# A decoder layer on eight cores: another order of the input projection's chunks, shared small steps in the first layer norm, and later issue of some inputs

## The diff under test

The chunks' order becomes dt, two B/C, z0, z1, two B/C, z2, z3, and then eight slots of two x chunks and one or two z chunks; the last slot is x14, x15, z14, z15. All x and z units get their low part on VectorE (the first four of them had it on GpSimd). The first layer norm takes the statistics of both halves and then one logarithm, one exponential and one chain of four small VectorE operations for both; the second half is turned first. Five inputs (tri, below, norm_w, b_out, the mask) move from the ScalarE and GpSimd queues to the SyncE queue behind the fourth weight piece. VectorE and GpSimd wait only for `par` where they waited for `par` and `norm_w`.

```diff
@@ def stream_plan():
-    bc = [("dt", 0)] + [("bc", c) for c in range(NBC)]
-    slots.append(("bc", bc, bc))
+    front = [[("dt", 0), ("bc", 0), ("bc", 1), ("z", 0), ("z", 1)], [("bc", 2), ("bc", 3), ("z", 2), ("z", 3)]]
+    for i, units in enumerate(front):
+        slots.append((("bc", i), units, units))
+    z = 4
     for g in range(NG):
-        kinds = {NG - 2: "xx", NG - 1: "zz"}.get(g, "xz")
-        pairs = {"xx": (g, g + 1), "zz": (g - 1, g), "xz": (g, g)}[kinds]
-        units = [(kind, GJ * i + j) for kind, i in zip(kinds, pairs) for j in range(GJ)]
+        units = [("x", GJ * g + j) for j in range(GJ)] + [("z", z + j) for j in range(1 + g % 2)]
+        z += 1 + g % 2
         slots.append((("in", g), units, units))
...
-    if _u[0] in ("x", "z") and _u[1] >= GJ:
+    if _u[0] in ("x", "z"):
         LO_ENGINE[_u] = "dve"
@@ sync
+                if n == NRAW:
+                    sp.dma_start(tri[:], d["tri"]).then_inc(rows_in, 16)
+                    sp.dma_start(below[:], d["below"]).then_inc(rows_in, 16)
+                    sp.dma_start(norm_w[:], d["norm_w"]).then_inc(rows_in, 16)
+                    sp.dma_start(b_out[:], d["b_out"].to_broadcast([T, DM])).then_inc(rows_in, 16)
+                    sp.dma_start(mask_raw[:]...).then_inc(mask_in, 16)
                 load_piece(n)
@@ tensor
+            turn_norm(1)
             turn_norm(0)
-            keep_busy(2, banks[2])
-            turn_norm(1)
-            keep_busy(5, banks[2])
+            keep_busy(6, banks[2])
             pe.wait_ge(ln_lo, NB)
@@ scalar
-            root(0)
+            act.wait_ge(ln_dve, 2 * NB + 1)
+            act.activation(ln_log[:, 0:NB], first_var, ACT.Ln).then_inc(ln_act, 1)
+            act.wait_ge(ln_act, 1)
+            act.activation(ln_r[:, 0:NB], ln_log[:, 0:NB], ACT.Exp, scale=-0.5).then_inc(ln_act, 1)
             split_hi("start", 0, 1)
-            root(1)
             normed(0)
-            split_hi("start", 1, 2)
-            for b in range(NB):
-                norm_hi(b)
-            split_hi("start", 2)
+            norm_hi(1)
+            norm_hi(0)
+            split_hi("start", 1)
...
+            for slot in [("bc", 1)] + [("in", g) for g in range(NG)]:
+                pending = len(units_of(slot, HI_ENGINE, "act"))
+                if slot == ("in", NG - 1):
                     decays(0)
                     decays(1)
+                for j, c in enumerate(SLOT_CHUNKS[slot]):
                     drain(c)
                     while v < len(CONVS) and CONVS[v] <= c - 3:
                         silu_of(v)
                         v += 1
+                    split_hi(slot, j, j + 1 if c < SLOT_CHUNKS[slot][-1] else pending)
+            for v in range(v, len(CONVS)):
+                silu_of(v)
@@ vector
-            moments(0)
-            dve.wait_ge(par_in, 32)
-            dve.tensor_tensor(bias[:], ...).then_inc(const_dve, 1)
-            moments(1)
-            better(0)
-            better(1)
-            normed(1)
+            for b in range(NB):
+                dve.wait_ge(x_in[b], 16)
+                dve.bn_stats(ln_stats[:, b, :], x[:, b, :]).then_inc(ln_dve, 1)
+            for b in range(NB):
+                dve.wait_ge(ln_dve, b + 1)
+                dve.bn_aggr(ln_mv[:, b, :], ln_stats[:, b, :]).then_inc(ln_dve, 1)
+            ... # variance + eps, then four small operations over [:, 0:NB]
+            normed(1)
+            dve.wait_ge(par_in, 16)
+            dve.tensor_tensor(bias[:], ...).then_inc(const_dve, 1)
+            norm_lo(1)
+            norm_lo(0)
...
+            split("start")                     # low parts of z0, z1, ahead of dt's softplus
...
             convolve(0, 2)
-            split("bc")
-            convolve(2)
+            split(("bc", 0))
+            convolve(2)
+            split(("bc", 1))
             for g in range(NG):
-                for unit in SLOTS[SLOT_NO[("in", g)]][1]:
-                    if unit[0] == "x" and unit[1] % GJ == 0:
-                        convolve(CONVS.index(CHUNK_NO[unit]))
-                if g < NG - 1:
-                    split(("in", g))
+                convolve(NBC + GJ * g)
+                split(("in", g))
```

More of the change, by code:

```diff
@@ L121 @@
 PLACE = {u: i for i, u in enumerate(PARTED)}
+NSTART = len(SLOTS[1][1])
 def split_slots():
@@ L128, in split_slots @@
     for i, u in enumerate(PARTED):
-        s = used_in[PARTED[i - NRING]] + 1 if i >= NRING else (0 if i < 1 + NBC else 1)
+        s = used_in[PARTED[i - NRING]] + 1 if i >= NRING else (0 if i < NSTART else 1)
         piece = INDEX[u] // PIECE - NRAW
@@ L164 @@
 LAST_IN = {bank: max(c for c in range(NCH) if PROJ_BANKS[c % len(PROJ_BANKS)] == bank) for bank in PROJ_BANKS}
+SLOT_CHUNKS = {name: [CHUNK_NO[u] for u in used] for name, _, used in SLOTS if name[0] in ("bc", "in")}
 CONVS = [c for c, u in enumerate(CHUNKS) if u[0] in ("bc", "x")]
@@ L314, in build @@
     mean_sq, part = spare[:, 0, :], spare[:, 1:3, :]
+    first_var, first_part, first_near = (banks[0][0:T, 480 + NB * n:480 + NB * (n + 1)] for n in range(3))
     def ln_spare(m, n):
@@ L329, in build @@
     ln_xn_dve = sem("ln_xn_dve")
+    ln_turned_first = [sem(f"ln_turned_first{b}") for b in range(NB)]
     c_hi_done, c_lo_done = sem("c_hi_done"), sem("c_lo_done")
@@ L372, in gu_bank, with wait_turned @@
         return banks[2 + c % GU_BANKS]
+    def wait_turned(eng, m):
+        if m < NB:
+            eng.wait_ge(ln_turned_first[m], 1)
+        else:
+            eng.wait_ge(ln_turned, m - NB + 1)
     def wait_normed(eng, m):
@@ L471, in pool_norms @@
         return sum(1 if m in SHARED else 2 for m in range(n))
+    LN_FIRST = 9
     def ln_steps(m, n):
         before, i = m // NB * NB, m % NB
+        if before == 0:
+            return LN_FIRST
         if before == NB:
-            return 7 * before + (3 * (i + 1) if n == 3 else 3 * NB + 4 * (i + 1))
-        return 7 * m + n
+            return LN_FIRST + (3 * (i + 1) if n == 3 else 3 * NB + 4 * (i + 1))
+        return LN_FIRST + 7 * (m - NB) + n
     with ctx, late, nc.Block() as block:
@@ L509, in _ @@
                     sp.dma_start(rank[:], d["rank"]).then_inc(router_in, 16)
+                if n == NRAW:
[3 more added lines that the diff above has]
+                    sp.dma_start(b_out[:], d["b_out"].to_broadcast([T, DM])).then_inc(rows_in, 16)
+                    sp.dma_start(mask_raw[:].rearrange("t (b s) -> t b s", b=NB), d["mask"].to_broadcast([T, NB, S])).then_inc(mask_in, 16)
                 load_piece(n)
@@ L534, in turn_norm @@
                     ins = pe.transpose(view[:, k, :], xn[:, m % NB, k * P:(k + 1) * P], ident[0:T, 0:T])
-                ins.then_inc(ln_turned, 1)
+                ins.then_inc(ln_turned_first[m] if m < NB else ln_turned, 1)
             def keys(p, s):
@@ L611, in _ @@
             ins.then_inc(u_turned, 1)
-            for c in range(2, 1 + NBC):
+            for c in range(2, SLOT_CHUNKS[("in", 0)][0]):
                 project(c)
@@ L682, in _ @@
                     pe.wait_ge(cb_out, 4)
-                    pe.wait_ge(rows_in, 48)
+                    pe.wait_ge(rows_in, 64)
                     segments(0)
-                for j in range(4):
-                    if g == NG - 1 and j == 3:
+                for c in SLOT_CHUNKS[("in", g)]:
+                    if c == NCH - 1:
                         turn_x(0)
-                    project(1 + NBC + 4 * g + j)
+                    project(c)
                 if 1 <= g <= 4:
@@ L910, in root @@
                 act.activation(ln_log[:, m:m + 1], ln_spare(m, 0), ACT.Ln).then_inc(ln_act, 1)
-                act.wait_ge(ln_act, 2 * m + 1)
+                act.wait_ge(ln_act, 2 * (m - NB) + 3)
                 act.activation(ln_r[:, m:m + 1], ln_log[:, m:m + 1], ACT.Exp, scale=-0.5).then_inc(ln_act, 1)
@@ L916, in normed @@
                 if m >= NB:
-                    act.wait_ge(ln_turned, m - NB + 1)
+                    wait_turned(act, m - NB)
                 act.activation(xn[:, m % NB, :], x[:, m % NB, :], ACT.Identity, bias=ln_shift[:, m:m + 1],
@@ L921, in norm_hi @@
             def norm_hi(m):
-                act.wait_ge(ln_turned, m + 1)
+                wait_turned(act, m)
                 act.activation(xt_hi[:, :, tok(m % NB)], ln_bank(m), ACT.Copy).then_inc(ln_hi, 1)
@@ L940, in _ @@
             act.dma_start(ident[:], d["ident"]).then_inc(ident_in, 16)
-            act.dma_start(norm_w[:], d["norm_w"]).then_inc(par_in, 16)
             act.dma_start(a_log[:], d["a_log"].to_broadcast([T, HEADS])).then_inc(tok_in, 16)
@@ L988, in _ @@
             act.wait_ge(taps_made, TAPS_STEPS)
-            split_hi("bc", 0, 1)
-            drain(1)
+            split_hi(("bc", 0), 0, 1)
             act.wait_ge(u_turned, 1)
             act.activation(u[:].rearrange("t b h -> t (b h)"), banks[2][0:T, 0:NB * HEADS], ACT.Copy).then_inc(u_out, 1)
-            split_hi("bc", 1, 2)
-            drain(2)
-            split_hi("bc", 2, 3)
```

(73 more changed lines are left out.)

## What the kernel has to compute

```python
# x: (16, 112, 512) f32; ctx_1024: (16, 375, 256); three pre-norm blocks with residuals
...
x = x + mixer(_layernorm(x))            # state-space mixer, below
x = x + cross_attention(_layernorm(x), ctx)
x = x + mixture_of_experts(_layernorm(x))
...
# mixer: D_SSM = 2048, 8 groups of 4 heads, K = 4
zxbcdt = (hidden_states @ W_in + b_in) * mup_vector      # 512 -> 4640
z = zxbcdt[..., :D_SSM]                                   # 16 chunks of 128 columns
xBC = zxbcdt[..., D_SSM:D_SSM + CONV_DIM]                 # 16 x chunks, 4 B/C chunks
dt = zxbcdt[..., D_SSM + CONV_DIM:]                       # 1 chunk (32 columns)
xBC = silu(causal_conv4(xBC) + conv_b)                    # x, B and C only, not z
dt = softplus(dt + dt_bias)
...                                                       # scan over time
y = y * silu(z)                                           # then group norm, W_out
```

## The kernel as it stood

| what | before |
|---|---|
| time, median of 3 runs | 410.14 us (409.73 to 410.75) |
| the profiled execution: time, span of the slowest core | 409.18 us, 406.2 us |
| TensorE busy over the span | 390.1 us (96%) |
| 9 to 18 us: TensorE, VectorE busy; granted clock | 4.76 us, 6.25 us; 0.71 |
| 24 to 34 us: TensorE, VectorE busy; granted clock | 7.42 us, 7.60 us; 0.96 |
| 34 to 76 us: TensorE, VectorE, ScalarE busy; granted clock | 42.00 us, 40.53 us, 31.18 us; 0.93 |
| 76 to 89 us: TensorE, VectorE, ScalarE busy | 11.46 us, 6.95 us, 10.14 us |
| 150 us to the end: TensorE busy | 250.86 us of 256.20 |

### One profiled run, no edit

One profiled execution on the slowest core, in us unless ns is written; L12 is line 12 of the kernel. 1 busy time (PEld: TensorE's weight loads), 2 busy tenths in 40 slices (PEclk: granted clock), 3 DMA queues, 4 the chain that ended last, 5 costly groups with the idle time before them and its releaser, 6 DMA issues.

```text
span 406.2 us, 7833 instructions; the slowest of 8 cores (403.4 to 406.2 us)
## 1 busy us (share of the span) xinstructions
PE 390.1 (96%) x2768; PEld 343.6 (85%) x2768; DVE 272.4 (67%) x670; ACT 235.7 (58%) x561; POOL 129.6 (32%) x142
## 2 busy tenths in 40 slices
PE   6697999989999999999999999999999999999996
PEld 6697999955555798899999999799999999999994
DVE  2559999858877664654545547748986867776752
ACT  2487776766464575766657668256564646464630
POOL 3765201026471365677457577120000000000000
PEclk9696999999999999999999999999999999999999
DMA  7863679202222845142132224123876666667301
GB/s 168 269 204 92 173 208 246 73 0 81 79 77 77 227 136 151 34 152 82 54 106 80 77 80 126 31 81 86 230 224 197 199 182 208 195 196 193 119 0 45
DMA packets 11621, 53.19 MB, mean 131 GB/s; under 512 B 1792, under 2 KB 2576, under 8 KB 11584
## 3 DMA queue, kind: packets, MB, share of 16 engines
q1 hardware_dynamic: 10832, 52.05, 44.3%
q0 software_dynamic: 192, 0.41, 0.7%
q10 hardware_dynamic: 560, 0.24, 0.2%
HBM read 52.24 MB, written 0.46 MB: 130 GB/s over the span
## 4 chain that ended last, share of the span: by engine, by line
PE 87%; DVE 5%; ACT 4%; DMA 2%; issue 1%; ACTq 0%; POOL 0%; DVEq 0%
PE bank L186 24%; PE bank L187 23%; PE bank L188 23%; PE bank L676 7%; PE bank L764 2%; PE bank L624 2%; DMA norm_w<-in_norm_w_dram 2%; PE bank L650 1%; PE bank L698 1%; PE bank L662 1%; PE bank L523 1%; ACT w_hi L905 1%; DVE conv L1386 1%; PE bank L534 1%; PE bank L636 1%
## 5 line engine op out<-in xcount | busy, mean ns | idle before, releaser
L186 PE MATMUL bank<-xt,w_hi 128*128 128x224 f32 x476 | 133.9, 281 | 3.6 <-DVE conv L1386 2.6
L187 PE MATMUL bank<-xt,w_hi 128*128 128x224 f32 x476 | 132.5, 278 | 0.0
L188 PE MATMUL bank<-xt,w_lo 128*128 128x224 f32 x476 | 132.0, 277 | 0.0
L905 ACT ACTIVATE w_hi<-w_raw 128x512 fp32r<-128x512 f32 x176 | 101.4, 622 | 4.3 <-DMA w_raw<-in_w_dram 4.3
L186 PEld LDWEIGHTS bank<-xt,w_hi 128*128 128x128 f32 x476 | 93.0, 195 | 7.4 <-issue 4.7
L187 PEld LDWEIGHTS bank<-xt,w_hi 128*128 128x128 f32 x476 | 93.0, 195 | 1.7 <-issue 0.2
L188 PEld LDWEIGHTS bank<-xt,w_lo 128*128 128x128 f32 x476 | 93.1, 196 | 0.0
L1178 POOL TENSOR_TENSOR w_lo<-w_raw,w_hi 128x512 fp32r<-128x512 f32 x59 | 74.9, 1290 | 50.8 <-ACT w_hi L905 50.6
L1310 DVE TENSOR_TENSOR w_lo<-w_raw,w_hi 128x512 fp32r<-128x512 f32 x117 | 76.5, 708 | 1.7 <-ACT w_hi L905 1.7
L1147 ACT ACTIVATE silu<-bank 128x224 f32<-128x224 f32 x33 | 11.8, 357 | 53.0 <-PE bank L188 53.0
L1673 DVE TENSOR_TENSOR scaled<-silu,scale 128x224 f32<-128x224 f32 (+3 forms) x41 | 15.9, 389 | 27.7 <-ACT silu L1147 27.6
(11 more groups left out here) (191 smaller groups left out, 754.1 us busy)
## 6 DMA issues: line engine op xcount, KB each, us to landing
w_raw<-in_w_dram SPq DMA_DIRECT2D x63, 768.0 KB, 4.9
w_raw<-in_w_dram SPq DMA_DIRECT2D x3, 256.0 KB, 10.1
c_raw<-in_ctx_t_dram SPq DMA_DIRECT2D x2, 376.0 KB, 7.0
x<-in_x_dram SPq DMA_DIRECT2D x2, 224.0 KB, 4.0
out_dram<-x SPq DMA_DIRECT2D x2, 224.0 KB, 2.5
b_out<-in_b_out_dram POOLq DMA_DIRECT2D x1, 224.0 KB, 11.3
par<-in_par_dram ACTq DMA_DIRECT2D x1, 148.0 KB, 3.5
mask_raw<-in_mask_dram POOLq DMA_DIRECT2D x1, 82.0 KB, 12.1
```

The lines of the kernel that those rows point to most:

```text
L186: pe.matmul(out, w_hi, x_hi, start=start, stop=False)
L187: pe.matmul(out, w_hi, x_lo, start=False, stop=False)
L188: return pe.matmul(out, w_lo, x_hi, start=False, stop=stop)
L905: act.activation(hi(unit), raw(unit), ACT.Copy).then_inc(hi_done["act"], 1)
```

## A guess before measuring

VectorE was taken to limit the 10 us on offer: 5 (start) + 5.4 (projection) - 2 (convolution waits) - 1 (end) = 7.4, perhaps 0.6 from full clock: 8 us, so 402.1 us, range 399 to 405.5.

## On the chip

The edit saved 1.5% of the run time.

The changed kernel took 404.3 us (median of 4 runs, 403.51 to 406.09) beside 409.94 us for the kernel before (409.56 to 410.75): ratio 0.9846, 95% interval 0.9817 to 0.9875. It is faster by 5.6 us. In a later comparison it took 401.48 us against 408.78. Some runs of the later comparisons were disturbed by more than 15 us and are left out of every median here, as they are of the ratios.

What follows compares the result with a forecast made beforehand.

Steps and rivals of the forecast that it cites:

- The start gives 5 us, because VectorE no longer waits for norm_w: Layer norm start: VectorE's 3.83 us wait for norm_w goes; first chunk near 12.5 us instead of 17.70, 5 us gained.
- What binds next is the dt weights: Start, after both halves' small steps near 7.6 us: dt weights (ScalarE got them at 8.74) bind, then the normalised first half.
- The stop of 2.6 us for the third B/C chunk's convolution goes, and with it 2.8 us of half speed: Projection: z chunks between B/C chunks remove TensorE's 2.6 us wait and about 2.8 us of half-speed matmuls, 5.4 us together.
- VectorE then makes TensorE wait 2 us again: Later projection: VectorE needs about 12 us per two slots against TensorE's some 11, so TensorE waits for convolutions, 2 us in all.
- The end of the stage loses 1 us: Projection's end: x14 and x15 drain behind two decays with table loads, their convolutions and SiLUs before the next: 1 us lost.
- A start at full clock gives 0.6 us: Start of the kernel: running at full clock perhaps adds 0.6 us, taking the sum from 7.4 to 8 us.
- What is gained reaches the end: From 150 us on TensorE is busy almost throughout, so whatever the start and the projection gain reaches the end.

## Afterwards

### Why the prediction was right: the start carried it, and two of its terms were off in opposite directions

The main cause of the gain is that small inputs left the first transfers, and that nothing waits for them there: with the late inputs alone, and the layer norm and the chunks as before, the kernel took 403.32 us against 409.12, 5.8 us less. Whether the move or the dropped wait carries more of this is not shown, since no run has one without the other. The whole change gave 7.3 us in the comparison in which it was measured beside its parts (401.48 against 408.78), and 5.6 us in the first measurement (404.3 against 409.94). The prediction was 402.1 us, 8 us less than before; its terms follow one by one, with means of the eight cores unless a core is named.

- **The start gives 5 us, because VectorE no longer waits for norm_w.** Right in size: the first chunk begins at 12.8 us instead of 17.6 (means of the eight cores). VectorE stood 3.83 us for 8 KB (norm_w, on a semaphore shared with the parameters) that took 7.2 us to land. But this wait was only part of it. With the shared layer norm alone, which also takes it away from the statistics, the first chunk began at 13.2 us, but the time was 405.23 us. Two things held the kernel up then, on the core read: ScalarE took the fourth weight unit only at 16.72 us, where it took it at 13.95 us once the small transfers were out of the way as well; and GpSimd, which still waited for norm_w until 8.51 us, made its first low part so late that TensorE stood 1.88 us for it. With the late inputs alone the first chunk began at 12.8 us and the last one ended 1.6 us earlier (74.4 against 76.0). The prediction left these effects of the late inputs unpriced. The Trainium skill, DMA: Bandwidth & Descriptors, section Issuing engines are not separate DMA queues, says that transfers started from different engines run on the same 16 DMA engines and interleave; this case agrees: with inputs started from ScalarE's and GpSimd's queues in front, that fourth unit of SyncE's came 2.77 us later (16.72 against 13.95 us).
- **What binds next is the dt weights.** Missed on the slowest core, and in the first traced execution on six more. On the slowest they came at 7.33 us instead of 8.74, ahead of the normalising at 8.09 us; what TensorE waited for was VectorE's normalising of the second half, 1.64 us long there. Only on core 0 did they bind: they came at 9.62 us, and TensorE waited 1.1 us more for the half that ScalarE normalises behind them (in the second execution 0.2 to 0.7 us, on three cores).
- **The stop of 2.6 us for the third B/C chunk's convolution goes, and with it 2.8 us of half speed.** Both went: with the start changed and the order left alone the stop was 2.6 to 2.9 us on seven cores, with the order changed too it was 1.0 us at most, and behind the first chunk no core fell to half clock before the last one ended. The half speed was over-sized: before, core 2 showed it for some 6 us, but the same stop left full clock on four of the eight cores. Those waited for convolutions 3.1 to 3.8 us in all, the cores at half speed only 2.6 or 2.7. The chunks took 60.6 to 61.5 us on the four, 61.3 us on a core where half speed was shorter, and 63.3 to 63.5 us on the other three, of which 0.9 us fell in a first chunk at half speed. So behind the stop half speed cost some 1.5 us on three cores (an estimate from these figures) and nothing that shows on five. The prediction read it from the slowest core alone, one of the three.
- **VectorE then makes TensorE wait 2 us again.** Over-sized. VectorE was busy 9.9 of 10 us in 34 to 44 us, and TensorE still waited for a convolution once at most, for 1.0 us at most, on every core of both executions of the change. This error and the last one cancel, which is luck: the chunks took 58.8 us instead of 62.0, 3.2 us less, where 3.4 was predicted (58.4 us in the second execution; in the first, cores 0 to 3 ran about 15 us of them at a granted clock of 0.81).
- **The end of the stage loses 1 us.** Right in mechanism, under-sized: from the last chunk to the first output projection it takes 10.3 us instead of 8.1, 2.2 us lost. VectorE works in order, and x15, drained at 72.00 us behind two table loads, has its convolution ahead of the first mixing, so TensorE stands 2.65 us. On the three cores that stay at full clock this costs 1.3 us, near the 1 us of the prediction. On the other five the granted clock then falls to half, so that four matmuls of the scan take 2.56 us on the slowest core instead of 1.73; they lose 2.6 to 2.9 us, and the prediction had not priced that. With the z chunks put last again the time fell from 401.48 to 399.86 us and the stretch from 10.6 to 9.0 us; the remaining 0.9 us over the 8.1 before is ScalarE's chain of table loads and drains.
- **A start at full clock gives 0.6 us.** It comes on more cores, but gives less: before, six of the eight began the first chunk at half speed (a weight load of 0.26 to 0.33 us instead of 0.19); after, three of eight in the first execution and one in the second. At half speed the loads follow one another at 0.21 us instead of 0.11, which adds up to 0.4 us as a mean of the cores before, 0.3 us after in the first execution and 0.1 us in the second: a gain of 0.1 to 0.3 us, and part of the chunks' time above.
- **What is gained reaches the end.** Right: the rest of the span behind the first output projection is 316.9 us before and, in the second traced execution of the change, after. Only in the first was it 318.7 us, at a granted clock of 0.81 for 7 to 15 us at a time on every core. This is the difference between the first trace's gain and its parts, and no effect of the change that a run shows. Part of the 2.8 us between the two measurements of the change (404.3 and 401.48 us) may be the same; the kernel before differed by 1.2 us between them (409.94 and 408.78). The Trainium skill, TensorE: Matmul & The Clock Gate, Part 1, describes a peak-current limiter that takes a die to 13/16 of its clock (81.2%) once a third core of it runs dense matmuls, and holds it there while the load lasts. The 0.81 of this trace agrees in size, but not in when: it lasted 7 to 15 us at a time, and the other seven traces of this case, with TensorE as busy on all eight cores, do not show it, so what sets it off stays open.

The order of the chunks, the largest part of the diff, was worth little in the end: alone it took the kernel from 408.78 to 406.89 us, and added to the new start it gave 1.7 us (403.2 to 401.48, with ranges that overlap; in the traces 0.9 us, 82.0 to 81.1 us at the first output projection). Alone it won 4.2 us at the last chunk and gave 2.5 of it back before the first output projection.

### What to carry to other kernels

At a cold start a small transfer issued ahead of the first weights can be paid for twice, as here: once by whoever waits on a semaphore that it shares (3.83 us of VectorE), once by the weights behind it (2.77 us for the fourth unit). Give a late input its own semaphore and issue it behind what the first work needs. When a stage is reordered to feed its busiest engine evenly, look at the last items too: what is last on an in-order engine stands ahead of the next stage's first operation, and a gain inside the stage can go back there. Look at the clock of each core, too: a stop that leaves one core at full clock can leave the next at half, and the slowest core is the one that counts.

### What the runs showed that was not expected

- The same stop of TensorE has two prices. With the new start and the old order all eight cores fell to half clock behind the stop for the third B/C chunk; in one execution of the kernel before, it was followed by full clock on core 0 and by half clock on core 2. Core 0's windows view (TensorE busy second, granted clock before the DMA share):

```profile
30.00:33.00 3.00, 0.42 (x4) 0.27 (x4) 2.96 (x11) 0.32 (x2) 0.00 (x0) 1.00 0.40 121
33.00:40.00 7.00, 6.79 (x58) 6.42 (x58) 6.95 (x14) 7.00 (x18) 5.73 (x10) 1.00 0.21 71
```

  and core 2's, of the same execution, with 29 matmuls in 6 us at 0.50:

```profile
31.00:34.00 3.00, 0.42 (x4) 0.26 (x3) 2.96 (x10) 0.20 (x1) 0.00 (x0) 0.88 0.41 74
34.00:40.00 6.00, 6.00 (x29) 6.00 (x29) 5.95 (x14) 6.00 (x15) 4.62 (x9) 0.50 0.26 100
```

- A granted clock of 0.81, between half and full speed, appeared in one execution of eight traced, on all eight cores within 130 to 150 us and on the four of one die also from about 22 to 37 us. Where it lasted 15 us twice behind the first output projection (cores 2 and 3), the rest of the span was 3.8 us longer than the usual 316.9 us (402.7 - 81.95 and 404.3 - 83.54).
- Behind the first output projection all traced kernels without that took the same time to 0.2 us (316.9 to 317.1 us as means of the eight cores; one core of 56 was 1.1 us off), whatever their start; differences of tenths in the early stages can be read straight from a trace there.
